# The second attention and the last expert layer as one program, with the experts' preparation placed in the attention's steps

## What was changed

`self_attention_1` and `experts_1` become `attention_experts_1`, one block without loops.

- Pair h = u-2 is scaled (from `y_r`, with its own root beside that of the layer norm), transposed, multiplied by the router and split in step u of the attention. ScalarE rounds, VectorE takes the second part.
- The weights come in nine tiles of 128 columns; in step u, ScalarE rounds tile u+3 and GpSimd takes its second part.
- The two tiles' products up that lead the experts are placed in the last attention step.
- The routing is done for 8 sequences at a time: the first half at the end of step 6 and in step 7, the second among the expert tiles 12 to 18. The last pairs are prepared in tiles 0 to 9.
- The 36 tiles follow each other in one sequence over the groups' borders.
- Tile 0 of each group (the shared expert) has no weighting product and no weighting multiplication.
- Gathers stop at the last pair. Sum and statistics of the output are made in two halves of a group.
- Tokens' parts take the place of the shared result and the running sums (`by_token`).

```diff
+                def turn_h(h):
+                    need(pe, h_scaled, h, 2)
+                    need(pe, logits_copied, h - 1, 1)
+                    for kc in range(KC):
...
+                            mm = pe.transpose(psum[:, T, kc * PAIR + j * P:kc * PAIR + (j + 1) * P], h_tok[:, j, kc * P:(kc + 1) * P],
+                                              ident[:])
...
+                    if 0 <= h:
+                        turn_h(h)
+                    if 0 <= t <= LAST:
+                        need(pe, staged, t, 1)
+                        need(pe, turn_copied, t - 1, 1)
+                        need(pe, ht_copied, h, 2)
...
+                    if u == LAST:
+                        need(pe, v_added, LAST, 1)
+                        need(pe, w_split, TILES1 - 1, 2)
+                        raise_(0, 0)
+                        raise_(0, 1)
+                    elif 0 <= h:
+                        need(pe, turn_copied, min(t, LAST), 1)
+                        router_scores(h)
...
+                for u in range(-2, NPAIR):
+                    step(u)
+                raise_(1, 1)
+                router_scores(LAST - 2)
+                pe.wait_ge(select_loaded, 16)
+                turn_comb(0)
+                turn_h(LAST - 1)
+                for i in range(ITEMS):
...
+                    if i + 2 < ITEMS:
+                        raise_(i + 2, 0)
+                        raise_(i + 2, 1)
...
+                    if i + 1 < ITEMS:
+                        expand(i + 1)
+                    if i == 0:
+                        need(pe, added, LAST, 2)
+                    lower(i)
...
+                    if 0 <= c < TILES1:
+                        need(act, w_loaded[c % 2], c // 2, 3 * 16)
+                        nc.scalar.copy(w_parts[:, 0, :, :, c * P:(c + 1) * P], w_in[:, c % 2]).then_inc(w_rounded.sem, 1)
+                        nc.scalar.copy(down_parts[:, 0, c], down_in[:, c % 2]).then_inc(w_rounded.sem, 1)
...
+                    if u == LAST:
+                        combine(0)
+                    if 0 <= d:
+                        scale_h(d)
+                    if 0 <= h and u < LAST:
+                        split_h(h)
+                        copy_logits(h)
...
+                    if u == LAST - 1:
+                        choose_first(0)
+                        choose_second(0)
...
+                def split_w(c):
+                    need(pool, w_rounded, c, 1)
+                    nc.gpsimd.tensor_tensor(w_parts[:, 1, :, :, c * P:(c + 1) * P], w_in[:, c % 2],
+                                            w_parts[:, 0, :, :, c * P:(c + 1) * P], ALU.subtract).then_inc(w_split.sem, 1)
+                    need(pool, w_rounded, c, 2)
+                    nc.gpsimd.tensor_tensor(down_parts[:, 1, c], down_in[:, c % 2], down_parts[:, 0, c], ALU.subtract) \
+                        .then_inc(w_split.sem, 1)
...
+                    if 1 <= u:
+                        root("r", u - 1)
+                    if 0 <= u + 3 <= LAST:
+                        root("c", u + 3)
+                    if 1 <= u and f <= LAST:
+                        fetch(f)
+                    if 0 <= u <= LAST:
+                        root("l", u)
+                    if 0 <= c < TILES1:
+                        split_w(c)
```

More of the change, by code:

```diff
@@ L1609, in _, with attention_experts_1 @@
                 steps(dve, step)
-def self_attention_1(nc, signals, ins, sb_, need_alone, psum, x_res, ident, half, idx, top, x_sh, rows_out, sums):
+def attention_experts_1(nc, signals, ins, out, sb_, need_alone, psum, x_res, ident, identb, half, idx, top0, by_token, rows_out,
+                        router, rms_w, rank_e):
     with ExitStack() as ctx:
@@ L1650, in self_attention_1 @@
         mean_var = {n: sb("mean_var_" + n, [P, 2, 2]) for n in norms}
[L1651 to L1682, removed]
@@ L1683, in self_attention_1 @@
-        gathered = [Signal(ctx.enter_context(nc.semaphore(f"a2_gathered{s}")), 0, 4 * 16) for s in range(2)]
-        T, Q, K, V, S, O = 0, 1, 2, 3, (4, 5), (6, 7)
[L1687 to L1696, removed]
+        var_eps = {n: sb("var_eps_" + n, [P, 2, 2]) for n in norms}
@@ new lines, in attention_experts_1 @@
+        rstd = {n: sb("rstd_" + n, [P, 2, 2]) for n in norms}
+        half4 = sb("half4", [P, 2, 2])
+        h_tok = sb("h_tok", [P, 2, D])
+        ht = sb("ht", [P, 2, KC, PAIR])
+        w_in = sb("w_in", [P, 2, 2, KC, P])
+        down_in = sb("down_in", [P, 2, D])
+        w_parts = sb("w_parts", [P, 2, 2, KC, TILES1 * P], F32R)
+        down_parts = sb("down_parts", [P, 2, TILES1, D], F32R)
+        select = sb("select", [COMB0, TILES1 * P], BF16)
+        logits = sb("logits", [P, NB, E1])
@@ new lines, in attention_experts_1 @@
+        y_var_eps = sb("y_var_eps", [P, 4])
+        y_rstd = sb("y_rstd", [P, 4])
+        ht_parts = by_token[:].bitcast(F32R)
+        silu = xt[:].rearrange("p s c t -> p s (c t)")
+        gated = q_pad[:].rearrange("p (s h) t -> p s (h t)", s=2)
+        act_ = w_in[:].rearrange("p s n c t -> p s (n c t)")
+        act_parts = result[:].rearrange("p s j n d -> p s j (n d)").bitcast(F32R)
+        y_out = w_all[:]
+        loaded, zeroed, scaled = semaphore("loaded"), semaphore("zeroed"), semaphore("scaled")
@@ new lines, in attention_experts_1 @@
+        staged = signals.named("staged", 1, NPAIR)
+        turned = signals.named("turned", 1, NPAIR)
+        turn_copied = signals.named("turn_copied", 1, NPAIR)
+        qk_done = signals.named("qk_done", 2, NPAIR)
+        qk_copied = signals.named("qk_copied", 6, NPAIR)
+        v_done = signals.named("v_done", 1, NPAIR)
+        v_added = signals.named("v_added", 1, NPAIR)
+        scores = signals.named("scores", 2, NPAIR)
+        max_taken = signals.named("max_taken", 2, NPAIR)
+        exps = signals.named("exps", 2, NPAIR)
@@ new lines, in attention_experts_1 @@
+        inverted = signals.named("inverted", 2, NPAIR)
+        normed = signals.named("normed", 2, NPAIR)
+        p_turned = signals.named("p_turned", 2, NPAIR)
+        p_copied = signals.named("p_copied", 2, NPAIR)
+        weighted = signals.named("weighted", 2, NPAIR)
+        att_copied = signals.named("att_copied", 2, NPAIR)
+        projected = signals.named("projected", 2, NPAIR)
+        biased = signals.named("biased", 1, NPAIR)
+        added = signals.named("added", 2, NPAIR)
+        stated = {n: signals.named("stated_" + n, 2, NPAIR) for n in norms}
@@ new lines, in attention_experts_1 @@
+        h_turned = signals.named("h_turned", 1, NPAIR)
+        ht_copied = signals.named("ht_copied", 2, NPAIR)
+        ht_rounded = signals.named("ht_rounded", 1, NPAIR)
+        ht_split = signals.named("ht_split", 1, NPAIR)
+        router_done = signals.named("router_done", 1, NPAIR)
+        logits_copied = signals.named("logits_copied", 1, NPAIR)
+        w_loaded = [Signal(semaphore(f"w_loaded{s}"), 0, 3 * 16) for s in range(2)]
+        w_rounded = signals.named("w_rounded", 2, TILES1)
@@ new lines, in attention_experts_1 @@
+        silu_done = signals.named("silu_done", 1, ITEMS)
+        raised = signals.named("raised", 1, ITEMS)
+        gate_used = signals.named("gate_used", 1, ITEMS - NG)
+        act_rounded = signals.named("act_rounded", 1, ITEMS)
+        act_split = signals.named("split", 1, ITEMS)
+        used = signals.named("lowered", 2, ITEMS)
+        summed = signals.named("summed", 2, NG)
+        y_stated = signals.named("stated", 4, NG)
+        y_moments = signals.named("moments", 4, NG)
+        y_rooted = signals.named("rooted", 4, NG)
@@ L1698, in self_attention_1, with expert, weighted_items @@
+        finished = signals.named("done", 4, NG)
+        stored = [Signal(semaphore(f"stored{s}"), 0, 32) for s in range(2)]
+        T, Q, K, V, S, O = 0, 1, 2, 3, (4, 5), (6, 7)
+        GATE, UP, EXPAND = (1, 2), (3, 4), (0, 5)
+        LAST = NPAIR - 1
+        def expert(i):
+            return i % TILES1
+        def weighted_items(i):
+            return i - i // TILES1
         with nc.Block() as block:
@@ new lines, in router_scores, with turn_comb @@
+                def router_scores(h):
+                    need(pe, ht_copied, h, 2)
+                    for j in range(2):
+                        for kc in range(KC):
+                            mm = pe.matmul(psum[:, T, j * E1:(j + 1) * E1], ht[:, h % 2, kc, j * P:(j + 1) * P], router[:, kc],
+                                           start=kc == 0, stop=kc == KC - 1)
+                    mm.then_inc(router_done.sem, 1)
+                def turn_comb(n):
+                    pe.wait_ge(routed, n + 1)
+                    for b in range(HALF):
+                        mm = pe.transpose(psum[0:COMB0, EXPAND[1 - n], b * 64:(b + 1) * 64].bitcast(BF16), comb[:, n * HALF + b], identb[:])
+                    mm.then_inc(comb_turned, 1)
@@ new lines, in raise_ @@
+                def raise_(i, n):
+                    g, t = divmod(i, TILES1)
+                    if t == 0:
```

(202 more changed lines are left out.)

740 lines of the change are left out of this document (280 added, 460 removed).

## The computation

```python
x = layernorm(x + L0_ffn(x))                # gathered expert rows, weighted, and the shared expert
x = layernorm(x + L1_attn(x))               # 4 heads of 64, softmax over 128 tokens, biases
x = layernorm(x + L1_xattn(x, ctx, ctx))    # x * (1 + decayed running sum of ctx * ctx)
x = layernorm(x + L1_ffn(x))
# L1_ffn:
h = rmsnorm(x) * rms_weight
logits = h @ router_w                       # 8 experts, top 2, weights from a softmax of the two
moe = sum_e w[:, e] * (silu(h @ w_gate[e]) * (h @ w_up[e])) @ w_down[e]
sh = (silu(h @ sw_gate) * (h @ sw_up)) @ sw_down
return moe + sh
```

## Where the time went without the edit

| | |
|---|---|
| median of 3 runs | 1103.3 us |
| profiled execution, its own time | 1098.98 us |
| its span in the trace | 1097.2 us |
| granted TensorE clock, mean | 0.885 |
| busy, share of the span | TensorE 77%, VectorE 59%, ScalarE 39%, GpSimd 37% |
| attention 1, first gather to last normalise | 712 to 872 us |
| preparation of experts 1 | 874 to 922 us |
| products of experts 1 | 922 to 1088 us |

### Profiler output for the unedited kernel

One profiled execution on the slowest core, in us unless ns is written; L12 is line 12 of the kernel. 1 busy time (PEld: TensorE's weight loads), 2 busy tenths in 40 slices (PEclk: granted clock), 3 DMA queues, 4 the chain that ended last, 5 costly groups with the idle time before them and its releaser, 6 DMA issues. The chain is left out here.

```text
span 1097.2 us, 20877 instructions
## 1 busy us (share of the span) xinstructions
PE 841.7 (77%) x6566; PEld 569.8 (52%) x6567; DVE 642.5 (59%) x1349; ACT 431.3 (39%) x991; POOL 407.4 (37%) x650
## 2 busy tenths in 40 slices
PE   3699899668878878875456899729878374999996
PEld 2466666423333323322134888717656263877875
DVE  6467676448778787883463111036676695455454
ACT  1133333217656656664312344417445152222221
POOL 5655461165656556533056000073544262000000
PEclk8799999859999988998879899959889756999998
DMA  3744532232222222210973343240101030000000
GB/s 103 189 103 103 163 76 47 45 92 75 74 75 68 65 68 71 72 27 31 373 243 104 108 130 115 96 123 22 39 19 20 28 110 0 1 21 19 0 19 19
DMA packets 86328, 86.58 MB, mean 79 GB/s; under 512 B 8329, under 2 KB 81505, under 8 KB 85553
## 3 DMA queue, kind: packets, MB, share of 16 engines
q1 hardware_dynamic: 82993, 76.77, 24.9%
q0 software_dynamic: 3264, 8.92, 2.7%
HBM read 40.51 MB, written 19.40 MB: 55 GB/s over the span
## 5 line engine op out<-in xcount | busy, mean ns | idle before, releaser
L1049 DVE TENSOR_REDUCE a_neg_max<-psum 128x2 f32<-128x512 f32 x256 | 166.0, 672 | 52.0 <-PE psum L939 51.2
L1000 ACT ACTIVATE a_probs<-psum 128x512 f32<-128x512 f32 x256 | 147.1, 595 | 73.4 <-PE psum L949 72.8
L939 PE MATMUL psum<-a_stack 64*128 64x256 bf16 x512 | 100.1, 293 | 28.9 <-DVE a_neg_max L1049 20.4
L2196 PE MATMUL psum<-m_ht_parts,m_w_parts 128*128 x432 | 107.6, 401 | 1.7 <-ACTq L112 1.7
L949 PE MATMUL psum<-a_stack 64*128 64x256 bf16 x512 | 98.5, 285 | 10.3 <-DMA a_stack<-a_max_rows 9.7
L2196 PEld LDWEIGHTS psum<-m_ht_parts,m_w_parts 128*128 128x128 f32 x432 | 80.9, 192 | 17.6 <-issue 1.9
L913 PE MATMUL psum<-a_probs,a_v_pad 128*32 128x256 f32 x1024 | 85.2, 406 | 3.5 <-ACT a_max_rows L978 1.7
L939 PEld LDWEIGHTS psum<-a_stack 64*128 64x128 bf16 x512 | 31.6, 97 | 104.9 <-DVE a_neg_max L1049 72.0
L554 DVE TENSOR_REDUCE neg_max<-psum 128x4 f32<-128x512 f32 x64 | 43.8, 685 | 50.3 <-PE psum L436 50.3
L1579 DVE COPY m_r_t<-psum 128x512 f32<-128x512 f32 x24 | 15.5, 686 | 86.0 <-PE psum L1490 86.0
L2290 POOL TENSOR_SCALAR m_mean_sq<-m_mean_var 128x4 f32<-128x4 f32 x4 | 0.8, 196 | 173.8 <-DVE m_mean_var L2278 173.8
(11 more groups left out here) (293 smaller groups left out, 1950.4 us busy)
## 6 DMA issues: line engine op xcount, KB each, us to landing
stack<-parts SPq DMA_DIRECT2D x48, 256.0 KB, 5.0
a_stack<-a_parts SPq DMA_DIRECT2D x96, 128.0 KB, 2.5
expert_rows<-m_zeros SPq DMA_DIRECT2D x1, 6144.0 KB, 25.2
m_r_tok<-expert_rows SPq DMA_DIRECT2D x12, 512.0 KB, 4.3
expert_results<-m_y_tok SPq DMA_DIRECT2D x12, 512.0 KB, 3.1
a_stack<-mask_scratch SPq DMA_DIRECT2D x32, 128.0 KB, 2.6
m_w<-in_l0m_w SPq DMA_DIRECT2D x1, 4096.0 KB, 23.0
m_w<-in_l0m_w SPq DMA_DIRECT2D x1, 2816.0 KB, 12.5
```

What stands on the lines that cost most here:

```text
L939: mm = pe.matmul(psum[:, B[n % 2], qc * T1:(qc + 1) * T1], head[:, 0, qc * P:(qc + 1) * P], head[:, 1], start=True, stop=True)
L1000: nc.scalar.activation(probs[:, (n ^ 1) % 8], psum[:, C[n % 2]], ACT.Exp).then_inc(exps.sem, 1)
L1049: nc.vector.tensor_reduce(neg_max[:, j, :, n % 2, n % 8 // 2], psum[:, B[n % 2]].rearrange("p (c t) -> p c t", t=T1), AX.X, ALU.max, negat ...
L2196: mm = pe.matmul(psum[:, 2 * n + t % 2], w_parts[:, wp, n, kc, t * P:(t + 1) * P], ht_parts[:, hp, kc, tokens], start=(kc, wp, hp) == prod ...
```

## A guess before measuring

It took a serial stretch of 50.4 us before the experts, more than any one engine, as what the kernel waits for. 50 + 4 + 5 + 4 - 10 - 6 - 4 - 4 was given as 39 to 45 us less: 1061 us (1042 to 1083).

## Timing with the edit

The edit cost 1.3% of the run time.

The changed kernel took 1118.13 us (median of 3 runs, 1116.93 to 1119.4) against 1103.3 us: ratio 1.0128, 95% interval 1.010 to 1.0157. It is slower by 1.3%; 42 us less were forecast.

The account below looks back on a forecast made before the run.

Parts of the forecast that it names:

- The step that failed: Expert stage: groups follow each other without refilling the pipeline and the shared expert needs no weighting, 4 us less together.
- The gap of 50.4 us: Between the attention's last normalise and the experts' first product: nearly all moved into attention steps or among expert products, 50 less.
- The clock comes back sooner: Start of the experts, at a granted clock of 0.76: without the idle stretch ahead, some 5 us less.
- GpSimd's weight splits: Attention steps: nine tiles cost 19 us on GpSimd, the wait for gathers hides perhaps half, 9 to 10 us back.
- TensorE's additions: Last attention steps, TensorE busy 11.54 of 12.00 us: about 2 us more in each of three steps, 6 us.
- the gather that is no longer made: Attention: the gather past the last pair goes, four issues of 987 ns, 4 us less.
- The first half of the routing: Ahead of the last attention step's maxima: a chain of small VectorE operations costs 4 us.
- Router, turns and second routing among the products: Among the expert products: this added work costs 4 us.
- the groups' joins and the lighter shared tile: Expert stage: no pipeline refill between groups and no weighting for the shared expert, 4 us less together.
- The strongest way to the other side: Expert stage, about 165 us, wholly at clock 0.76: some 50 us more, kernel about 1110 us; slower by over 0.5%: 0.03.

## Review

### Why the prediction was wrong

The forecast was 1061 us (1042 to 1083), with 0.94 on faster; 1118.13 us came, 14.8 us slower than before. The main cause is a wait that the change makes in the expert stage. TensorE's product that spreads the token weights of tile i+1 comes behind the products up of tile i+2, just ahead of the products down of tile i; VectorE has its weighting of tile i+1, which needs that product, in front of its split of tile i, which the products down need. Each of 32 waits is 1.38 us or longer, the distance from tile to tile is 6.07 us or a little more in place of 4.36, and TensorE waits 47.9 us in all where it waited 4.2 in 7 waits. With that product issued one group of products earlier, and nothing else, the kernel took 1069.79 us, 48.3 us less; with the product left late and VectorE's split moved ahead of the weighting it took 1068.19 us; the kernel before with only this product made late took 1160.62 us, 55.7 us more, of which 51.0 lie from the first product down to the end. Taking away either link of the chain removes it, and adding the late product alone makes it.

The Trainium skill, page "PSUM — Partial Sum Buffer", section "Engine vs sequencer instructions", says that the queues of ScalarE, VectorE and GpSimd are strictly first in, first out. The trace agrees: the split of tile i, whose last input (the rounded part from ScalarE) was there at 976.81 us, started at 982.15 us, after the weighting at 981.55 that had waited 2.52 us for its product.

Point by point:

- **The step that failed.** The prediction took the expert stage over as it was ("groups follow each other without refilling the pipeline, and the shared expert needs no weighting: 4 us together") and spent its rows on what leaves the gap in front of it. The lead of the spreading product went from two tiles to one, in plain sight in the diff, and no sum had a term for it: +51.4 us from the first product down to the end (163.9 to 215.3 us), of which 46.4 go when the product is issued earlier (168.9 us). The price could be read before: 0.39 us for the product and 0.69 and 0.68 us for the two VectorE operations, 1.76 us together; the tiles came 1.71 us further apart.
- **The gap of 50.4 us between the attention's last normalise and the first expert product is removed.** Right: from the last scores to the first product down it takes 26.3 us, 56.0 us less, and this holds the refund for the clock as well.
- **The clock comes back sooner, worth 5 us.** The direction is right: the first twelve products up took 5.26 us before and 3.01 us now. No run measures its worth apart; it is part of the 56.0 us. The 0.76 was a mean from 905 to 950 us; the kernel before had a clock of 0.77 from 922 to 933 us and 1.00 from 933 us on, so behind its first product down there was next to nothing to win.
- **GpSimd's weight splits cost 9 to 10 us.** Too small. The operations cost what was reckoned, 1260 + 764 ns a tile against 2.1 us. But with the splits taken off GpSimd, on top of the early spreading product (ScalarE copied the weights a second time instead), the start-up and the steps were 13.8 us shorter together and the kernel 15.4 us faster. Of the 18.2 us that the operations of nine tiles last, far more than half came back. In the steps the splits push GpSimd's bias addition beside VectorE's two-input gain, whose first operation of each pair then takes 1.28 us in place of 0.42.
- **TensorE's additions cost 6 us in the steps.** Not seen. Without the splits on GpSimd, and with the transposes and router products all there, seven steps took 106.7 us, against 108.2 before; the gather that is no longer made is in that difference, and the two were not measured apart. The start-up stayed at 34.3 us there against 30.3 before, for which no cause was shown.
- **The first half of the routing costs 4 us.** The chain is there: the last step's maxima start 5.4 us after its scores (875.95 and 881.34 us), where the step before needs 1.5. What the kernel lost by it was not measured apart.
- **Router, turns and second routing among the products cost 4 us, and the groups' joins and the lighter shared tile give 4 back.** With the early spreading product, the stretch from first product down to the end is 168.9 us against 163.9: 5 us longer, where the two were to cancel. It was not taken apart; the mean clock in the stretch was 0.97 against 0.98.
- **The strongest way to the other side** was named as the low clock through the whole expert stage. The time ended on that side by another road; the mean clock from the first product down to the end was 0.99 in the changed kernel and 0.98 before.

The written sum gives 39 us less; nothing in it stands for the 45 at the other end of its span. With the spreading product issued early the kernel is 35.1 us faster than the kernel before (1069.79 against 1104.87), and the stretches of the two profiles add up to nearly the same, 35.0 us: from the first gather to the last scores 16.3 us longer, from there to the first product down 56.3 shorter, from there to the end 5.0 longer. The forecast's terms for these three are 12 longer (10 for the splits, 6 for TensorE, 4 back for the gather), 51 shorter (50 and 5, less 4 for the routing) and nothing. The first two misses nearly cancel, which is luck; the third is about what is missing of the 39.

The Trainium skill, page "SBUF — State Buffer", section "Who interferes with whom", says that a VectorE instruction with two SBUF inputs contends with a GpSimd instruction that reads SBUF, that one in a two-port mode contends with GpSimd, and that one with at most one SBUF input outside those modes does not. The rows agree for the first and the last kind: the gain, with two SBUF inputs, took 1279 ns beside GpSimd's bias addition and 413 ns free of it, and the two reductions from PSUM that ran beside a split, at 760.72 and 761.61 us, took 0.69 us each, where the others took 0.66 to 0.69.

### What to carry to other kernels

When a loop is written anew, compare for each producer how many units ahead of its consumer it is issued, on every engine, and not only what work there is: a product of 0.39 us, moved from two tiles ahead to one, cost 48 us. The test is to follow the in-order queue of the consumer: what stands behind the instruction that waits for the late product, and does the producing engine wait for that before it issues the next one? Work put on GpSimd to fill its idle time is priced with what it does to VectorE's operations on two SBUF inputs, those beside it and those beside the GpSimd operations that it pushes back.

### What the runs showed of the hardware

- The same part of the program took several microseconds more or less in different profiled kernels: the first gather of attention 1 stood at 712.4 and 719.8 us in two kernels with the same code up to there, and at 716.7 to 721.8 us in the changed kernel and the three made from it. Why is not shown. Differences of single profiles are best taken between events inside the stage.
- The products up read their tokens as four pieces of 128 columns in the changed kernel, and as one piece of 512 before; over 432 products one took 399 ns and 401 ns in the mean, and twelve at a clock of 1.00 took 2.92 and 2.91 us. The pieces cost nothing measurable.
- With the late product in it, the expert stage kept a granted clock of 1.00 from 905 to 950 us though TensorE was busy for only 35.33 of these 45 us.
